# Halving the seams around the feed-forwards of a two-layer conditioned transformer kernel

## The chip, the cores and the metric

The kernel runs on the 8 cores of one Trainium2 chip, four cores on each die. Every core takes one of the 8 sequences and all the weights; no core talks to another. The metric is the device time of the slowest core, in microseconds (us). A measurement of this kernel can tell a change of about 2% from no change.

The engines are named as the profile names them: PE (TensorE, matrix products), PEld (its weight loads), DVE (VectorE), ACT (ScalarE), POOL (GpSimd), SP (SyncE, which issues nearly all DMAs).

## The reference

Each core computes two transformer layers on x of 512 tokens by 512 features, with 16 heads of 32 dimensions. Both layers take shifts, scales and gates from the conditioning vector c.

```
layer 0:  mod = silu(c) @ w_ada + b_ada                      # 6 x 512
          h   = layernorm(x) * (1 + scale_msa) + shift_msa
          x  += gate_msa * (attention(h @ w_qkv) @ w_proj + b_proj)
          h2  = layernorm(x) * (1 + scale_mlp) + shift_mlp
          x  += gate_mlp * (gelu(h2 @ w_fc1 + b_fc1) @ w_fc2 + b_fc2)      # hidden 2048
layer 1:  mod = c @ ada_w.T + ada_b
          h   = rmsnorm(x) * norm1_w * (1 + scale_msa) + shift_msa
          q, k, v = h @ qkv_w.T ; q, k = rmsnorm per head, then 3-d rotary on 30 of 32 dimensions
          x  += gate_msa * (attention(q, k, v) @ proj_w.T + proj_b)
          h2  = rmsnorm(x) * norm2_w * (1 + scale_mlp) + shift_mlp
          x  += gate_mlp * ((silu(h2 @ w1.T) * (h2 @ w3.T)) @ w2.T)        # hidden 1365
```

## The kernel before, in words

**Products.** Every float32 operand of a large product is split into a rounded high part and a remainder, its low part, and a product of two tiles is three matmuls: high by high, low by high, high by low (`three_products`, L579 to L581; `down_product`, L592 to L594; the output projection, L737 to L739). One chunk of the feed-forward is 128 hidden features for all 512 tokens: four tiles of 128 features of the model, so 12 matmuls with 512 moving columns.

**The order of work** is written out by hand: `schedule` returns one list of steps, and each engine walks through the whole list and executes, in that order, its own share of each step. An engine that waits in one step therefore holds up everything behind it in its own queue. Semaphores (`wait_ge`, `then_inc`) tie the engines together.

**Seams.** Between an attention or feed-forward and what follows there is a seam, built by `tail(stage, product)`. There are three: stage 0 (after the attention of layer 0, into its feed-forward), stage 1 (after the feed-forward of layer 0, into the attention of layer 1) and stage 2 (after the attention of layer 1, into its feed-forward). The tokens are four tiles of 128, t = 0 to 3. In a seam stand, for each token tile:

- the last products: `proj` (for stages 0 and 2: c from 0 to 3 as `part`, the last c as `final`, since the last head group comes late) or `last` (stage 1);
- `update`: DVE multiplies the product in PSUM by the gate (L1094), and DVE (L1098) or POOL (L1183, for stage 0 and t = 0 and 2) adds it to x;
- `stats`: in layer 0 DVE computes mean and variance (L971, L973) and POOL four small operations (L1138 to L1142); in layer 1 ACT squares and sums (L786) and POOL does two (L1104, L1106);
- `apply`: ACT writes the normalised tile xn (L792, L795);
- `turn`: PE transposes the tile, four 128x128 transposes (L630).

Then, once for all 512 tokens: `whole` (DVE, L1008) scales and shifts feature tiles 2 and 3, `modulate` (ACT, L852 and L849, two operations for feature tiles 0 and 1 and one for each of 2 and 3; then DVE, L1016, the low parts), and `gate` (DVE, L993). PE's first product waits for the low part of each feature tile (`h_ready`).

Beside this each seam computes the shift, the scale and the gate of what follows: `mod_rows` (PE, L609, then ACT copies the row, L838) and `mod_out` (PE, L619 or L622, then DVE, L980 to L986). In the list before, all three stand behind the last products, among the transposes.

**Behind the seams.** In layer 0 POOL executes `bias`, five operations of 128x512 (L1174 and L1178), once the gate and the normalised tiles exist. The first chunks' results go through ACT (L915 or L918) and DVE (L927, L929), and the same two engines split the next weight pieces into high and low (`split`, L423 and L435). Behind stage 1 stand the products `Q` in token order, each followed by a copy and a square on ACT (L863, L869), a sum on DVE (L1027), the inverse root on POOL (`rms`, L1104 and L1106, 128x16) and the rotation on DVE (`rope`, L468 to L481).

## Time and profile before

| | |
|---|---|
| times of three runs | 504.83, 509.65, 510.71 us |
| median | 509.65 us |
| profiled execution: span of the slowest core (core 7) | 513.8 us |
| profiled execution: spans of the eight cores | 494.4 to 513.8 us |
| PE, DVE, ACT, POOL busy in the span of core 7 | 93%, 56%, 40%, 25% |

The profile is one execution of its own, and its span on the slowest core is the only time of that execution; it lies 4.15 us above the median of the three runs. The cores finish up to 19.4 us apart although they do the same work, and the page shows the slowest. Times in the rows are us from the start of the core's span unless marked ns.

### The profile page before, as it was taken

How to read it: one execution, taken by the hardware profiler on the slowest of the kernel's cores; microseconds unless marked ns; L12 is line 12 of the kernel's file. 1: busy time of each engine (PE TensorE's matmuls, PEld its weight loads, DVE VectorE, ACT ScalarE, POOL GpSimd, SP SyncE). 2: the span in 40 equal slices, each digit the busy share in tenths (PEclk: the TensorE clock that was granted, in tenths of full speed). 3: DMA queues.
4: the chain of work that ended last, by engine and by line, in shares of the span. 5: the costliest groups of instructions: out<-in, count | busy, mean ns of one | idle time of the engine just before them, and what ended most of it. 6: DMA issues, size and time to landing. Idle time of an engine off the chain costs nothing.

```text
span 513.8 us, 6013 instructions; the slowest of 8 cores (494.4 to 513.8 us)
## 1 busy us (share of the span) xinstructions
PE 476.2 (93%) x2204; PEld 298.0 (58%) x2204; DVE 289.3 (56%) x345; ACT 206.0 (40%) x332; POOL 126.3 (25%) x134
## 2 busy tenths in 40 slices
PE   1699899999988999999899788999999989999996
PEld 0476653222555888888568563332226578888874
DVE  2558645868566936543267676776754466512324
ACT  2361155677327323522463334555562663202000
POOL 5430013022153300100349597044210200000000
PEclk9989899999998999999979875788888888899999
DMA  7859831455234382222332315067140424300002
GB/s 213 284 163 225 165 85 42 103 128 163 83 86 160 72 274 104 83 82 82 82 104 82 90 34 125 22 186 183 25 152 13 153 94 136 111 0 1 0 0 83
DMA packets 30759, 54.87 MB, mean 107 GB/s; under 512 B 3637, under 2 KB 4917, under 8 KB 30730
## 3 DMA queue, kind: packets, MB, share of 16 engines
q1 hardware_dynamic: 29722, 54.40, 38.0%
q8 instruction: 18, 0.29, 0.2%
q10 hardware_dynamic: 1008, 0.08, 0.1%
q14 instruction: 11, 0.09, 0.1%
HBM read 40.71 MB, written 1.05 MB: 81 GB/s over the span
## 4 chain that ended last, share of the span: by engine, by line
PE 70%; issue 12%; DVE 5%; POOL 4%; DMA 3%; POOLq 2%; ACT 2%; SPq 1%; DVEq 0%; ACTq 0%
PE psum L579 10%; PE psum L580 9%; PE psum L581 9%; PE psum L704 9%; PE psum L714 7%; PE psum L722 6%; PE psum L686 5%; PE psum L592 3%; PE psum L594 3%; PE psum L593 3%; DMA raw<-in_qk 3%; POOL sinv L1106 2%; PE psum L737 1%; POOLq L1105 1%; PE psum L739 1%
## 5 line engine op out<-in xcount | busy, mean ns | idle before, releaser
L892 ACT ACTIVATE probs<-psum 128x512 f32<-128x512 f32 x128 | 69.5, 596 | 53.2 <-PE psum L704 52.9
L1040 DVE TENSOR_REDUCE row_max<-psum 128x2 f32<-128x1024 f32 x64 | 76.3, 1217 | 25.8 <-PE psum L686 25.4
L579 PE MATMUL psum<-h_high,w_high 128*128 128x512 f32 (+1 forms) x184 | 76.5, 416 | 8.7 <-DVE h_low L1016 8.7
L580 PE MATMUL psum<-h_low,w_high 128*128 128x512 f32 (+1 forms) x184 | 75.1, 408 | 0.0
L581 PE MATMUL psum<-h_high,w_low 128*128 128x512 f32 (+1 forms) x184 | 74.9, 407 | 0.0
L704 PEld LDWEIGHTS psum<-stacks 98*128 98x128 f32 x128 | 21.6, 209 | 56.9 <-ACT probs L892 44.9
L704 PE MATMUL psum<-stacks 98*128 98x512 f32 x128 | 52.5, 492 | 0.0
L579 PEld LDWEIGHTS psum<-h_high,w_high 128*128 128x128 f32 (+1 forms) x184 | 36.4, 198 | 21.1 <-issue 11.4
L592 PE MATMUL psum<-stacks,qk 128*128 128x512 f32 (+1 forms) x108 | 42.7, 395 | 0.2 <-DVE stacks L435 0.2
L594 PE MATMUL psum<-stacks,qk 128*128 128x512 f32 (+1 forms) x108 | 42.5, 393 | 0.0
L593 PE MATMUL psum<-stacks,qk 128*128 128x512 f32 (+1 forms) x108 | 42.5, 393 | 0.0
L581 PEld LDWEIGHTS psum<-h_high,w_low 128*128 128x128 f32 (+1 forms) x184 | 36.5, 199 | 8.3
L580 PEld LDWEIGHTS psum<-h_low,w_high 128*128 128x128 f32 (+1 forms) x184 | 36.6, 199 | 7.5
L435 DVE TENSOR_TENSOR w_low<-raw,w_high 128x2048 fp32r<-128x2048 f32 (+2 forms) x16 | 37.1, 2327 | 3.9 <-ACT w_high L423 3.4
L714 PE MATMUL psum<-probs,values 128*32 128x512 f32 x256 | 37.9, 667 | 0.1
L722 PE MATMUL psum<-probs,ones 128*32 128x512 f32 x256 | 37.8, 666 | 0.0
L1081 DVE TENSOR_TENSOR full<-psum,full 128x512 f32<-128x512 f32 (+1 forms) x11 | 7.6, 691 | 50.1 <-PE psum L581 50.1
L686 PE MATMUL psum<-qk 32*128 32x512 f32 x128 | 28.9, 534 | 5.0 <-DVE row_max L1040 3.1
L918 ACT ACTIVATE full<-psum 128x512 f32<-128x512 f32 (+1 forms) x11 | 6.6, 598 | 62.8 <-PE psum L581 62.8
L579 PE MATMUL psum<-w_high,h_high 128*128 128x512 f32 x64 | 28.0, 437 | 0.7 <-DVE h_low L1016 0.7
L1059 DVE RECIPROCAL full<-full 128x256 f32<-128x256 f32 x12 | 20.8, 1744 | 12.8 <-ACT full L903 12.8
L927 DVE CAST qk<-full 128x512 fp32r<-128x512 f32 (+1 forms) x27 | 12.6, 466 | 26.9 <-ACT full L915 25.9
(131 smaller groups left out, 721.3 us busy)
## 6 DMA issues: line engine op xcount, KB each, us to landing
raw<-in_mod SPq DMA_DIRECT2D x12, 1024.0 KB, 6.5
stacks<-qk SPq DMA_DIRECT2D x96, 128.0 KB, 2.4
raw<-in_a SPq DMA_DIRECT2D x6, 1024.0 KB, 7.0
raw<-in_down SPq DMA_DIRECT2D x6, 1024.0 KB, 7.2
raw<-in_qk SPq DMA_DIRECT2D x4, 1024.0 KB, 11.4
raw<-in_v SPq DMA_DIRECT2D x2, 1024.0 KB, 7.1
raw<-in_proj SPq DMA_DIRECT2D x2, 1024.0 KB, 8.2
raw<-in_g SPq DMA_DIRECT2D x2, 1024.0 KB, 6.5
```

The lines of the kernel that those rows point to most:

```text
L579: pe.matmul(target, sh, mh, start=(i == 0), stop=False)
L580: pe.matmul(target, sh, ml, start=False, stop=False)
L581: mm = pe.matmul(target, sl, mh, start=False, stop=(i == len(terms) - 1))
L592: pe.matmul(acc, hh, wh[0:w, c, :], start=first, stop=False)
L593: pe.matmul(acc, hh, wl[0:w, c, :], start=False, stop=False)
L594: return pe.matmul(acc, hl, wh[0:w, c, :], start=False, stop=final)
L686: mm = pe.matmul(bank[h], qk_high[rows, g, 0, qt * P:(qt + 1) * P], qk_high[rows, g, 1, :], start=True, stop=True)
L704: pe.matmul(bank[4 + h % 2], keys[0:AROWS, g % 2, h, kt * P:(kt + 1) * P], queries[0:AROWS, g % 2, h, :], start=True, stop=True).then_inc( ...
L714: mm = pe.matmul(bank[O_BANK][HD * h:HD * (h + 1), :], values[:, kt, dims], probs[:, kt % 2, h, :], start=(kt == 0), stop=(kt == TT - 1))
L722: mm = pe.matmul(bank[S_BANK][HD * h:HD * (h + 1), :], ones[:], probs[:, kt % 2, h, :], start=(kt == 0), stop=(kt == TT - 1))
L892: act.activation(probs[:, kt % 2, h, :], bank[4 + h % 2], ACT.Exp, scale=SCALE).then_inc(*exped.post((l, g, kt, h)))
L1040: dve.tensor_reduce(row_max[:, g % 2, heads, qt], psum[:, heads, :], AX.X, ALU.max).then_inc(*max_read.post((l, g, qt, pair)))
```

## The change

The tokens of the three seams are handled in two halves of 256 (`PARTS`; the entry into the attention of layer 0 stays whole). `apply`, `turn`, `whole` and `modulate` of the first half come ahead of `stats`, `apply` and `turn` of the second. A half of two feature tiles shares one PSUM bank. The first four chunks of each feed-forward (`EARLY`) run as `up_half`: twice as many matmuls, each with 256 moving columns, the first half's ahead of the second's. In stage 1 the second half is prepared behind the first two Q products. Shift and scale are computed between the last products and the gate inside the first half's modulation. The scratch of `update` moves to `full`, and the natural-order q and k of layer 1 move to `probs[:, 1]`.

```diff
+EARLY = ((("a", 0), ("a", 1), ("a", 2), ("a", 3)), (("a", 0), ("g", 0), ("a", 1), ("g", 1)))
+PARTS = (1, 2, 2, 2)
...
+        whole = [("whole", n, part) for part in range(2)]
+        modulate = [[("modulate", n, part, c) for c in range(DC)] for part in range(2)]
+
+        banks = (0, 2, 4, 1, 3, 5) if stage == 1 else (4, 4, 0, 5, 6, 1)
+        rows = [("mod_rows", l, of, b) for of, b in zip((shift, scale, gate_of), banks)]
+        outs = [("mod_out", l, of, b) for of, b in zip((shift, scale, gate_of), banks[3:])]
         if stage == 1:
 
-            s = [product[0], update[0], product[1], stats[0], update[1], product[2], apply[0], stats[1], update[2], turn[0],
-                 product[3], apply[1], stats[2], turn[1], update[3], apply[2], turn[2], rows[0], rows[1], outs[0], stats[3],
-                 outs[1], apply[3], rows[2], turn[3], outs[2]]
+            s = [product[0], update[0], stats[0], product[1], update[1], stats[1], rows[0], apply[0], product[2], outs[0],
+                 rows[1], update[2], apply[1], product[3], outs[1], update[3], turn[0], turn[1]]
         else:
-            s = [*product, update[0], update[1], stats[0], update[2], stats[1], rows[0], update[3], apply[0], rows[1],
-                 outs[0], stats[2], turn[0], apply[1], outs[1], stats[3], turn[1], apply[2], apply[3],
-                 rows[2], turn[2], turn[3], outs[2]]
-        return s + [("whole", n)] + [("modulate", n, c) for c in range(DC)] + [("gate", l, gate_of)]
+            part, final = product
+            s = [part[0], rows[0], part[1], outs[0], rows[1], final[0], update[0], final[1], update[1], stats[0], stats[1],
+                 part[2], part[3], outs[1], apply[0], final[2], update[2], apply[1], final[3], update[3], turn[0], turn[1]]
+        s += [whole[0], modulate[0][0], stats[2], modulate[0][1], rows[2], apply[2], modulate[0][2], outs[2], stats[3],
+              modulate[0][3], apply[3], ("gate", l, gate_of)]
+        after = [turn[2], turn[3], whole[1], *modulate[1]]
+        if stage == 1:
+            return s, after
+        early = EARLY[l]
+        half = lambda part: [("up_half", kind, l, j, part) for kind, j in early]
+        return s + half(0)[:2] + after + half(0)[2:] + half(1)
...
+            first, second = Q(0, 0), Q(0, 1)
+            s += [first[0], second[0], *after, first[1], second[1]] + [("high", ("v", 1, 0), c) for c in range(DC)]
+            s += [("rms", 0, 0), ("split", ("v", 1, 0), "parts", "dve")] + Q(0, 2)
...
+        def turn_place(s, c, t):
+
+            first = 0 if s % 2 == 0 else 4
+            if PARTS[s] == 1:
+                return first + c, t * P
+            return first + 2 * (t // 2) + c // 2, (c % 2) * (N // 2) + t % 2 * P
...
+                elif kind == "up_half":
+                    what, l, j, side = step[1:]
+                    p = (what, l, j // 4)
+                    w, a = width(l, j), j % 4 * P
+                    if side == 0:
+                        if j % 4 == 0:
+                            wait_split(pe, p)
+                        banks.claim(pe, up_bank(l, what, j), *((activated, (l, j)) if what == "a" else (gated, (l, j))))
+                    _, wh, wl = views(p)
+                    columns = tokens(2 * l + 1, side)
+                    mm = three_products(bank[up_bank(l, what, j)][0:w, columns],
+                                        [(wh[:, c, a:a + w], wl[:, c, a:a + w], h_high[:, c, columns],
+                                          h_low[:, c, columns]) for c in range(DC)],
+                                        (2 * l + 1, side) if (what, j) == ("a", 0) else None)
+                    if side == 1:
+                        mm.then_inc(*up_filled.post((what, l, j)))
...
                     if c >= 2:
-                        act.wait_ge(*whole.at((s, c)))
-                        ins = act.activation(h_high[:, c, :], fulls[c], ACT.Copy)
+                        act.wait_ge(*whole.at((s, side, c)))
+                        ins = act.activation(h_high[:, c, columns], fulls[c][:, columns], ACT.Copy)
                     else:
-                        for target in (fulls[c], h_high[:, c, :]):
-                            ins = act.activation(target, bank[turn_bank(s, c)], ACT.Identity,
+                        for target in (fulls[c][:, columns], h_high[:, c, columns]):
+                            ins = act.activation(target, turned_view(s, side, c), ACT.Identity,
...
-                    dve.wait_ge(*modulated.at((s, c)))
-                    dve.tensor_tensor(h_low[:, c, :], fulls[c], h_high[:, c, :].bitcast(F32), ALU.subtract
-                                      ).then_inc(*h_ready.post((s, c)))
+                    dve.wait_ge(*modulated.at((s, side, c)))
+                    dve.tensor_tensor(h_low[:, c, columns], fulls[c][:, columns], h_high[:, c, columns].bitcast(F32),
+                                      ALU.subtract).then_inc(*h_ready.post((s, side, c)))
```

## Rows read from the trace of the kernel before

**Rows 1.** Span and granted clock of one core that was not the slowest.

```profile
core 0: 494.4 us, clock 0.976
```

**Rows 2.** Timeline, PE, seam 0: projection, first chunk, first down product.

```profile
134.60 0.47 PE L737 MATMUL psum<-w_high,h_high 128*128 128x512 f32 x1
...
145.36 0.39 PE L739 MATMUL psum<-w_high,h_low 128*128 128x512 f32 x1
...
159.27 0.47 PE L579 MATMUL psum<-h_high,w_high 128*128 128x512 f32 x1 [1.52 <-DVE h_low L1016]
...
170.93 0.39 PE L592 MATMUL psum<-stacks,qk 128*128 128x512 f32 x1
```

**Rows 3.** Timeline of core 7, seam 0: what PE does between those products.

```profile
145.68 1.92 PE L609 MATMUL psum<-raw,cond_wide 128*32 128x512 f32 x16
...
147.53 1.05 PE L619 MATMUL psum<-pick,row 128*128 128x1 f32 x8
...
149.32 0.66 PE L630 MATMUL psum<-ident,probs 128*128 128x128 f32 x4 [0.73 <-ACT probs L792]
```

**Rows 4.** Timeline of core 7, seam 0: POOL's statistics, ACT's apply and modulation.

```profile
146.85 0.24 POOL L1138 TENSOR_SCALAR offset<-mv 128x1 f32<-128x1 f32 x1 [3.08 <-DVE mv L973]
...
148.45 0.81 ACT L792 ACTIVATE probs<-x,offset,rstd 128x512 f32<-128x512 f32 x1 [0.98 <-POOL offset L1142]
...
156.92 0.78 ACT L852 ACTIVATE probs<-psum,modT 128x512 f32<-128x512 f32 x1 [0.71 <-PE psum L630]
...
157.60 0.77 ACT L852 ACTIVATE h_high<-psum,modT 128x512 fp32r<-128x512 f32 x1
```

**Rows 5.** Groups by line: xcount | busy us, mean ns | idle before.

```profile
L1016 DVE TENSOR_TENSOR h_low<-probs,h_high 128x512 fp32r<-128x512 f32 x16 | 10.7, 688 | 2.9 <-ACT h_high L852 2.5
...
L903 ACT ACTIVATE full<-psum 128x512 f32<-128x512 f32 x6 | 3.6, 600 | 0.9 <-PE psum L722 0.8
...
L474 DVE TENSOR_TENSOR swapped<-probs,swap 128x256 f32<-128x256 f32 x8 | 3.1, 429 | 0.3
```

**Rows 6.** Timeline behind seam 0: POOL's bias beside DVE and splits.

```profile
163.55 1.91 ACT L423 ACTIVATE stacks<-raw 128x2048 fp32r<-128x2048 f32 x1
...
163.99 7.73 POOL L1178 TENSOR_TENSOR x<-x,gated_bias 128x512 f32<-128x512 f32 x4
164.21 1.63 DVE L929 TENSOR_TENSOR qk<-full,qk 128x512 fp32r<-128x512 f32 x1
...
172.19 2.28 DVE L435 TENSOR_TENSOR stacks<-raw,stacks 128x2048 fp32r<-128x2048 f32 x1
```

**Rows 7.** Timeline of core 7, seam 1 and behind it.

```profile
247.60 0.40 PE L594 MATMUL psum<-stacks,qk 128*128 128x512 f32 x1
...
258.77 0.76 PE L579 MATMUL psum<-w_high,h_high 128*128 128x512 f32 x1 [0.68 <-DVE h_low L1016]
...
264.85 0.69 DVE L1027 TENSOR_REDUCE ssum<-row 128x16 f32<-128x512 f32 x1 [2.93 <-ACT row L869]
...
265.63 2.24 POOL L1104 TENSOR_SCALAR sinv<-ssum 128x16 f32<-128x16 f32 x1 [7.32 <-DVE ssum L1027]
...
286.17 1.70 PE L663 MATMUL psum<-ident,probs 128*128 128x128 f32 x8 [3.59 <-DVE probs L481]
```

**Rows 8.** Cores 0 and 7: stretch, PE, PEld, DVE, ACT, POOL busy, PEclk.

```profile
256.00:260.00 4.00, 3.12 (x7) 1.55 (x8) 2.13 (x3) 3.27 (x6) 3.04 (x1) 0.57 1.04 382
...
256.00:260.00 4.00, 3.32 (x7) 1.36 (x6) 2.82 (x4) 3.57 (x6) 2.31 (x1) 0.50 0.97 299
```

**Rows 9.** Timeline of core 7, seam 2: projection, one square, first chunk.

```profile
388.75 0.55 PE L737 MATMUL psum<-w_high,h_high 128*128 128x512 f32 x1
...
401.21 0.43 PE L739 MATMUL psum<-w_high,h_low 128*128 128x512 f32 x1
...
405.57 0.62 ACT L786 ACTIVATE probs<-x 128x512 f32<-128x512 f32 x1
...
412.47 0.52 PE L579 MATMUL psum<-h_high,w_high 128*128 128x512 f32 x1 [1.31 <-DVE h_low L1016]
```

More of the change, by code:

```diff
@@ L126, in tail @@
             ("update", stage), ("stats", n), ("apply", n), ("turn", n)))
-        rows = [("mod_rows", l, shift, b), ("mod_rows", l, scale, b + 1), ("mod_rows", l, gate_of, b + 1)]
-        outs = [("mod_out", l, shift, b + 2), ("mod_out", l, scale, b), ("mod_out", l, gate_of, b + 3)]
+        whole = [("whole", n, part) for part in range(2)]
+        modulate = [[("modulate", n, part, c) for c in range(DC)] for part in range(2)]
+        banks = (0, 2, 4, 1, 3, 5) if stage == 1 else (4, 4, 0, 5, 6, 1)
@@ L151, in schedule @@
           ("split", ("qk", 0, 0), "dve", "dve", "pool"), ("mod_out", 0, SCALE_MSA, 7), ("turn", 0, 3)]
-    s += [("whole", 0)] + [("modulate", 0, c) for c in range(DC)]
+    s += [("whole", 0, 0)] + [("modulate", 0, 0, c) for c in range(DC)]
     for l in range(2):
@@ L169, in schedule @@
         else:
-            s += [("ones",), ("gate_in", 3)] + [("high", ("v", 1, 0), c) for c in range(DC)]
+            s += [("ones",), ("gate_in", 3)]
             ring = iter([4, 5, 6, 7] * 8)
@@ L238, in schedule @@
         if l == 0:
-            s += tail(1, last)
+            closing, after = tail(1, last)
+            s += closing
         else:
@@ L488, in acc_bank, with turned_view, tokens @@
             return t if s % 2 == 0 else 4 + t
-        def turn_bank(s, c):
-            return c if s % 2 == 0 else 4 + c
+        def turn_place(s, c, t):
[3 more added lines that the diff above has]
+            return first + 2 * (t // 2) + c // 2, (c % 2) * (N // 2) + t % 2 * P
+        def turned_view(s, side, c):
+            b, start = turn_place(s, c, side * TT // PARTS[s])
+            return bank[b][:, start:start + N // PARTS[s]]
+        def tokens(s, side):
+            return slice(side * N // PARTS[s], (side + 1) * N // PARTS[s])
         def up_bank(l, what, j):
@@ L741, in _ @@
                         mm.then_inc(*projected.post((2 * l, t)))
-                elif kind in ("a", "g"):
+                elif kind == "up_half":
[14 more added lines that the diff above has]
+                        mm.then_inc(*up_filled.post((what, l, j)))
+                elif kind in ("a", "g") and (kind, step[2]) not in EARLY[step[1]]:
                     l, j = step[1:]
@@ L1093, in _ @@
                         dve.wait_ge(*biased.at(s))
-                    dve.tensor_tensor(fulls[t], bank[acc_bank(s, t)], gate[:, s % 2, :], ALU.mult
+                    if t >= 2 and adder(s, t - 2) == "pool":
+                        dve.wait_ge(*x_done["pool"].at((s, t - 2)))
+                    dve.tensor_tensor(full[:, t % 2, :], bank[acc_bank(s, t)], gate[:, s % 2, :], ALU.mult
                                       ).then_inc(*acc_read.post((s, t)))
@@ L1097, in _ @@
                         dve.drain()
-                        dve.tensor_tensor(x[:, t, :], x[:, t, :], fulls[t], ALU.add
+                        dve.tensor_tensor(x[:, t, :], x[:, t, :], full[:, t % 2, :], ALU.add
                                           ).then_inc(*x_done["dve"].post((s, t)))
```

56 lines of the change are left out of this document (30 added, 26 removed).

## The prediction

> **What bounds the kernel now.** I read the page's shares of busy time first, then the chain that ended last, then the three seams in the timeline, engine by engine. PE is busy 93% of the slowest core's 513.8 us, and around the feed-forwards the chain runs through PE alone; so a seam is worth what PE loses in it, and inside a seam one must ask what PE waits for. The slowest core is not typical: core 0 has the same work in 494.4 us [rows 1]. I take core 7, which the page shows. Its span lies 4.15 us above the median of the runs; I make the sums as differences in its seams and add them to the median, 509.65.
>
> Seam 0: the projection's 48 matmuls start at 134.60, the last at 145.36, so one of 512 columns takes (145.36-134.60)/47 = 0.229 us. The first chunk starts at 159.27 and the first down product at 170.93 [rows 2]. From projection to down product that is 36.3 us, for 96 such matmuls (22.0). Between them PE does other things the seam cannot do without: three mod_rows at 0.96 each (1.92 for two), two mod_outs at 1.05 (the gate's is as long) and four transposed tiles at 0.66 [rows 3], together 8.7 with the gate's. That leaves 5.6 us of waiting and of slower clock. This is all that a better order could win here. Seam 2: from 388.75 [rows 9] to the end of 96 matmuls (first chunk from 412.47, 48 at (401.21-388.75)/47 = 0.265) it is 36.8 with 0.35 of waiting at the start; the work is 25.4 and, stretched like the matmuls (8.7 x 0.265/0.229), 10.0 of mods and transposes: about 1.4 is lost. Seam 1: last product at 247.60, first Q at 258.77 [rows 7], 10.9 us with 7 to 8 of other PE work in it. But there PE isn't what ends last afterwards: the transposes at 286.17 wait for DVE's rotation, which hangs on POOL's inverse roots, and those on the first sum at 264.85 [rows 7]. What counts at seam 1 is when that sum starts.
>
> **The common effect on PE.** Four of the six mod operations of stages 0 and 2 move ahead of the last finals. They hold PE 4.0 us (0.96+1.05+0.96+1.05) while the finals wait; the same work is merely done earlier. The real difference is order: after the move one half can be modulated while the other is normalised. Eight half chunks are 96 matmuls of 256 columns in place of 48 of 512. No row shows 256 columns. The weight load that goes with each takes part of the time; the nearest rows are the 512-column spacing, 0.229, and the four transposes of 128 columns in 0.66, at most 0.165 each [rows 2, 3]. Half of 0.229 is 0.115, the floor, and 0.165 the ceiling; I take 0.12, nearer the floor, because a 128-column spacing of 0.165 contains the pipeline's end. Extra: 96 x 0.005 = 0.5 us a feed-forward, at most 4.8. By the Trainium skill (TensorE: Matmul & The Clock Gate, Back-to-back issue gap) 256 columns need 262 cycles, 0.109 us at 2.4 GHz, against 0.216 for 512; by that estimate the extra would be 0.1 us a feed-forward.
>
> **Half operations elsewhere.** DVE takes 0.429 for 256 columns against 0.688 for 512 [rows 5]: splitting costs 0.17 a pair. ACT's copy of 512 is 0.60; its half lies between 0.30 and 0.60, I take 0.40, and for the PSUM operation with bias, whose starts are 0.68 apart [rows 4], 0.45.
>
> **Seam 0, step by step.** (Clock times continue core 7's.) PE: part 0 to 136.7, shift row 137.6, part 1 139.7; the shift's mod_out needs ACT's copy, which sits behind the last head's split in ACT's queue, so it ends 141.2; scale row 142.2, finals 0 and 1 143.6, parts 2 and 3 147.7, scale out 148.7, finals 2 and 3 150.1, turns 0 and 1 151.4. DVE ends update 3 at 151.7. Now the first half: ACT has feature tile 0 at 152.4 and tile 1 at 153.3; DVE's whole (0.5 each) ends 152.75, low 0 at 153.2, then stats 2 (0.95 with its variance) 154.15, low 1 154.6. POOL needs 1.6 us per tile from mean to apply [rows 4]: 155.9. ACT's queue holds apply 2 ahead of modulate 2 and 3, so these wait: apply 2 ends 156.75, modulate 2 157.15, low 2 157.6, stats 3 158.6, low 3 159.05, gate 159.75. PE starts its first products at 155.05, 4.2 us earlier than before, but stops for lows 2 and 3 and then for the gate, whose bank the second chunk takes: two half chunks are done at 161.2. Then turns 2 and 3 (apply 3 ends 161.15) to 162.45, and PE has 24 half matmuls, to 165.35. The second half without hindrance: whole to 163.5, lows at 163.95, 164.8, 165.2, 165.65: just in time, and the four chunks end 171.1 against 170.93.
>
> Two costs come on top. POOL's bias used to run beside DVE work that had slack: its four adds took 7.73 us, 1.93 each, and DVE's L929 beside it took 1.63 instead of 0.69, so each holds the other up by about 1 us [rows 5, 6]. It starts when apply 3 and the gate are done, at 161.2, so it now lies on the second half's lows. These then come near 164.3, 166.0, 167.7 and 168.1, each behind an add; PE ends the chunks at 172.8. By the Trainium skill (SBUF — State Buffer, SBUF: two separate sides) VectorE with two SBUF inputs and GpSimd exclude each other for a whole instruction; by that rule the lows would pay and the PSUM-fed whole wouldn't, as I placed it, and the rows above agree in size. And the first down product needs its weights split, which starts behind the first chunk's activation: gelu 0.7, ACT's high 1.91, DVE's low 2.28 [rows 6]. Chunk 0 used to be complete 8.2 us before the down product; now, with its halves apart, 4.3 us: 168.6+0.7+1.9+2.3 = 173.6. Before, this was covered by three more chunks; now it is next to last in line. Seam 0: 173.6-170.9 = +2.7 us. Bounds: -1 if half operations are at their floors and POOL comes late, +5.5 if the half matmuls cost 0.14.
>
> **Seam 2.** Statistics are on ACT: 0.62 and a 0.19 readout for each square [rows 9]; no bias. PE ends finals 406.0, turn 1 407.3 (before, the finals ended 401.4). ACT then is the bound: modulate 0 408.3, stats 2 409.15, modulate 1 410.05, gate row 410.65, apply 2 411.4, modulate 2 411.8, stats 3 412.6, modulate 3 413.0: 5.7 us in a row. PE waits 2.25 for the gate's row (its mod_out stands ahead of the products) and 0.65 for low 3 and the gate; from 414.2 it is covered. Four chunks end 427.2 against 412.47+48x0.265+0.3 = 425.5. Net +1.9, rounded for half matmuls at this clock; bounds -1 and +5.
>
> **Seam 1.** Finals at 250.1 (two rows and an out are ahead), scale out 251.1; DVE's three mod operations, 0.65, stand ahead of update 3, which ends 253.3; whole 254.4; lows 254.85, 255.6, 257.3, 258.5. Q(0,0) ends 259.2, Q(0,1) 262, turns 2 and 3 263.2. ACT's queue now holds the second half's modulation ahead of the first square: modulate 3 at 265.85, square 266.5, sum from 266.55 against 264.85: +1.7. ACT's four copies of the v weights (2.19 us) stand behind the squares too, so DVE's split ends 272.5, and the second sum and first rotation start 2.2 later than before. POOL's first root no longer meets DVE's split (L1104 took 2.24 there [rows 7]), which gives back its own delay but not the rotation's. +2.2 at full clock. All cores drop to the lower of the two clock levels here: the granted clock is 0.57 and 0.50 in 256 to 260, of which 0.50 is 1.2 GHz [rows 8], after PE had been busy in pieces. In the new order PE has 2.3 us without work ahead of the gate's mod_out, so the drop should stay; in a stretch to 260 it would cost the mod_out 0.85 more and six Q matmuls 0.2 each, and the wait behind: +2.3. The old order paid for its drop in Q(0,0) too. Between +2.2 and +4.5 I take +3.3; bounds 0 and +6. Earlier loads by SP (behind mod_rows) win nothing: no product in a seam waits for one.
>
> **Sum.** 2.7+3.3+1.9 = 7.9; 509.65+7.9 = 517.5 us. Nothing behind the seams takes it up, since PE is full in both feed-forwards, and behind seam 1 the chain of rotations is the bound.
>
> **Rivals.**
> A, the other side: the first half's early start pays. If modulate 2 and 3 don't lose their 3.3 us (153.3 to 156.4 and on) behind apply 2 and stats 3, the half chunks run from 155 without a stop and all of seam 0's 5.6 us but the mods' is won: -4; seam 2's loss of 1.4 goes: -1.5 with a tenth from earlier mods; seam 1 breaks even with a slightly earlier update, -0.5. Sum -6, 503.6. It decides at the point where apply 2 ends before 154.5. For it: the products' first matmul does come 4 us earlier. Against: POOL's 1.6 us and DVE's 0.95 for stats 2 stand in series behind update 2 in either kernel.
> B, a wash: the halves cost their 0.5 us and the rest cancels, bias and split stay hidden: +1 to +3, 511.5.
> C, the clock: PE's sparse 10 us in seams 0 and 2 drop it to the lower level and it stays there through the half chunks: 24 half matmuls at 0.23 instead of 0.12 and two turns cost 3 us more at each: 523.5. For it: seam 1's rows. Against: in seam 0 before, the first chunks ran at full spacing after an equally long gap. This is also the Trainium skill's rule (TensorE: Matmul & The Clock Gate, HAM oscillation): gaps between bursts of matmuls send the clock to half; the trace agrees at seam 1 [rows 8].
>
> **How the numbers follow.** My forecast, +4 to +12, has 0.52, of it 0.17 above 519.8; A 0.17, of it 0.05 below 499.5; B 0.15; C 0.16, above 519.8. About 2% (10.2 us) is what a measurement of this kernel can tell from no change, so faster 0.05, slower 0.17+0.16 = 0.33, same 0.62. Range: 504 leaves out 0.10 of A, 524 leaves out 0.08 of C and the top.
>
> **What would show it.** In the changed profile: first half matmul of seam 0 about 4 us earlier in relation to the projection's start, then two stops before 161; L1016 of the second half longer than 0.43 beside L1178; the first down product 39 us behind the projection's start (36.3 before) with a wait for DVE's L435; spacing of 256-column matmuls near 0.12; in seam 2 ACT without a gap between turn 1 and modulate 3, and 38.5 us where it was 36.8; at seam 1, from the last L594 to L663, 39.6 us where it was 38.6, on top of 2.3 us more ahead of that L594 (two rows and an out, less the two transposed tiles that stood between the products). Wrong it would be if ACT's half operations took nearer 0.3, or if the second half were ready long before PE asks.

## The result, and the profile after

The changed kernel took 525.66 us in the median of five executions (521.40 to 526.36), the kernel before 510.71 (504.83 to 516.52) beside it: a ratio of 1.032, 95% interval 1.023 to 1.041, slower. The forecast was 517.5, its range ended at 524. Ratios here and below leave out executions more than 1.5% above the fastest of their kernel and those in which the cores of one die all ran late at a lower clock.

Cores first, as [rows 1] did for before: span and mean granted clock of the profiled execution (524.62 us).

```profile
core 0: 500.4 us, clock 0.966
core 1: 511.0 us, clock 0.946
core 2: 520.5 us, clock 0.928
core 3: 500.7 us, clock 0.966
...
core 6: 522.8 us, clock 0.918
core 7: 502.9 us, clock 0.973
```

Cores 0 and 3 carry the change and nothing else: 500.4 us against 494.4 in [rows 1], +6. Cores 1, 2 and 6 carry something more, and core 6 sets the time. To see where, I cut each core's span at fixed matmuls. In us, undisturbed cores unless said:

| stretch | before | after |
|---|---|---|
| first scores to first projection, layer 0 | 61.5 (core 3: 66.0) | 61.5 (core 1: 73.6, cores 2 and 6: 80.8) |
| first projection to first down product (seam 0) | 36.2 to 36.9 | 38.6 to 39.0 |
| first to last down product, layer 0 | 76.2 | 79.2 |
| last down product to first rotated transpose (seam 1) | 38.1 to 39.1 | 38.0 to 39.6 |
| projection to first down product, layer 1 (seam 2) | 43.9 (cores 0, 2, 4) | 44.4 (cores 0 to 3) |
| first projection of layer 0 to the end | 359.0 to 360.1 (cores 0, 2, 4) | 364.6 to 366.9 (cores 0 to 3, 7) |

The biggest difference, 19.3 us, stands in the first line, ahead of every seam, in code that is the same in both kernels. Windows of the changed kernel there, cores 0 and 6 (columns as in [rows 8], the granted clock third from the right):

```profile
76.00:80.00 4.00, 4.00 (x24) 1.18 (x24) 2.90 (x3) 1.89 (x5) 4.00 (x4) 1.00 0.00 0
...
80.00:84.00 4.00, 4.00 (x25) 1.28 (x24) 2.45 (x2) 2.13 (x4) 0.23 (x1) 1.00 0.19 68
```

```profile
76.00:80.00 4.00, 4.00 (x18) 1.15 (x20) 1.68 (x3) 1.74 (x4) 4.00 (x4) 0.56 0.00 0
...
80.00:84.00 4.00, 4.00 (x16) 0.99 (x12) 1.49 (x2) 1.08 (x2) 0.09 (x1) 0.50 0.19 68
```

On core 6 TensorE drops to the lower level (0.50, that is 1.2 GHz) at 76.5 us and stays there for 44 us; on core 0 it doesn't. Busy PE says nothing here: 4.00 of 4.00 in both, yet 25 matmuls against 16. Core 3 of the kernel before has the same drop, 10 us long.

The slowest core of the kernel before, core 7, has another disturbance, and the table leaves it out: its attention in layer 0 took 61.5 us like the others', but from the first projection to the end it took 379.2 us. Cores 7 and 0 of the kernel before:

```profile
340.00:344.00 4.00, 4.00 (x23) 1.23 (x16) 3.85 (x4) 1.39 (x4) 0.00 (x0) 0.81 0.86 259
```

```profile
340.00:344.00 4.00, 4.00 (x28) 1.27 (x24) 2.69 (x6) 2.37 (x6) 1.29 (x1) 1.00 0.57 160
```

In layer 1 core 7 has a granted clock of 0.81: its attention there takes 77.4 us against 68.4 on core 0, its seam 2 49.5 against 43.9. Core 6 of the kernel before shows the same. The profiled execution of the changed kernel has no core like that, but the one of its second run has six; no run explains the 0.81.

Now seam 0 of core 7, which answers to [rows 2 to 6]. TensorE:

```profile
152.58 0.66 PE L661 MATMUL psum<-ident,probs 128*128 128x128 f32 x4 [0.20 <-ACT probs L837]
153.17 1.07 PE L636 MATMUL psum<-raw,cond_wide 128*32 128x512 f32 x8
155.75 1.12 PE L649 MATMUL psum<-row,pick 128*128 128x512 f32 x2 [1.51 <-ACT row L883]
...
159.54 0.39 PE L606 MATMUL psum<-h_high,w_high 128*128 128x256 f32 x1 [1.96 <-DVE h_low L1065]
160.71 0.39 PE L606 MATMUL psum<-h_high,w_high 128*128 128x256 f32 x1 [0.55 <-DVE h_low L1065]
...
161.77 0.28 PE L606 MATMUL psum<-h_high,w_high 128*128 128x256 f32 x1
161.89 0.28 PE L607 MATMUL psum<-h_low,w_high 128*128 128x256 f32 x1
...
162.85 1.04 PE L661 MATMUL psum<-ident,probs 128*128 128x128 f32 x8
167.75 0.39 PE L606 MATMUL psum<-h_high,w_high 128*128 128x256 f32 x1 [0.64 <-DVE h_low L1065]
169.16 0.39 PE L606 MATMUL psum<-h_high,w_high 128*128 128x256 f32 x1 [0.80 <-DVE h_low L1065]
175.05 0.50 PE L619 MATMUL psum<-stacks,qk 128*128 128x512 f32 x1 [0.59 <-DVE stacks L450]
```

ScalarE, and what stands beside it on GpSimd and VectorE, same core:

```profile
155.09 0.61 ACT L883 ACTIVATE row<-psum 128x512 f32<-128x512 f32 x1
157.91 0.81 ACT L837 ACTIVATE probs<-x,offset,rstd 128x512 f32<-128x512 f32 x1 [2.22 <-POOL offset L1193]
158.63 0.70 ACT L896 ACTIVATE h_high<-probs 128x256 fp32r<-128x256 f32 x2
162.10 0.82 ACT L837 ACTIVATE probs<-x,offset,rstd 128x512 f32<-128x512 f32 x1 [2.76 <-POOL offset L1193]
```

```profile
159.41 0.69 DVE L1018 BATCH_NORM_STATS2 stats<-x 128x6 f32<-128x512 f32 x1
...
164.99 4.46 DVE L1065 TENSOR_TENSOR h_low<-probs,h_high 128x256 fp32r<-128x256 f32 x4
...
163.45 5.37 POOL L1229 TENSOR_TENSOR x<-x,gated_bias 128x512 f32<-128x512 f32 x4
```

The first half's third and fourth blocks (L896) are ready to be copied at 155.7 but stand behind an application that waits 2.22 us for GpSimd; TensorE waits for them at 159.54 and 160.71. The fourth tile's statistics (L1018, 159.41) stand behind those blocks' lows, so the application of that tile is late too, and with it the whole second half. Its four lows take 4.46 us beside GpSimd's additions; alone one takes 0.43.

Seam 1 of core 7, for [rows 7]:

```profile
263.83 0.60 ACT L910 ACTIVATE probs<-psum 128x512 f32<-128x512 f32 x1 [0.41 <-PE psum L608]
266.56 0.60 ACT L910 ACTIVATE probs<-psum 128x512 f32<-128x512 f32 x1 [2.12 <-PE psum L608]
...
269.86 0.64 ACT L916 ACTIVATE row<-probs 128x512 f32<-128x512 f32 x1
...
292.21 1.94 PE L693 MATMUL psum<-ident,probs 128*128 128x128 f32 x8 [6.39 <-DVE probs L496]
```

The first query row is copied at 263.83, its square comes at 269.86, and TensorE waits 6.39 us for the rotation where it waited 3.59 in [rows 7].

### The profile page after: what moved, and what is told of

Its sections match the earlier page's. It is cut to its first block, busy times and chain, and to the rows that moved or that the text cites. A ratio compares the mean times of both kernels' runs of the same rounds, so it can differ in the third digit from the quotient of the medians.

```text
span 522.8 us, 6251 instructions; the slowest of 8 cores (500.4 to 522.8 us)
## 1 busy us (share of the span) xinstructions
PE 478.1 (91%) x2300; PEld 297.3 (57%) x2300; DVE 291.0 (56%) x363; ACT 208.9 (40%) x350; POOL 123.1 (24%) x134
## 4 chain that ended last, share of the span: by engine, by line
PE 69%; issue 13%; DVE 7%; POOL 4%; DMA 3%; POOLq 2%; ACT 1%; DVEq 1%; SPq 1%; ACTq 0%
PE psum L734 9%; PE psum L606 9%; PE psum L607 8%; PE psum L608 8%; PE psum L744 7%; PE psum L752 7%; PE psum L716 5%; DMA raw<-in_qk 3%; PE psum L619 3%; PE psum L621 3%; PE psum L620 3%; POOL sinv L1157 2%; PE psum L767 2%; DVE row_max L1089 1%; PE psum L769 1%
## 5 line engine op out<-in xcount | busy, mean ns | idle before, releaser
L606 PE MATMUL psum<-h_high,w_high 128*128 128x512 f32 (+2 forms) x216 | 81.6, 378 | 10.6 <-DVE h_low L1065 10.6
L607 PE MATMUL psum<-h_low,w_high 128*128 128x512 f32 (+2 forms) x216 | 78.9, 365 | 0.0
L608 PE MATMUL psum<-h_high,w_low 128*128 128x512 f32 (+2 forms) x216 | 78.8, 365 | 0.0
L734 PE MATMUL psum<-stacks 98*128 98x512 f32 x128 | 56.8, 528 | 0.0
L606 PEld LDWEIGHTS psum<-h_high,w_high 128*128 128x128 f32 (+1 forms) x216 | 41.6, 193 | 20.0 <-issue 8.6
L607 PEld LDWEIGHTS psum<-h_low,w_high 128*128 128x128 f32 (+1 forms) x216 | 41.9, 194 | 7.0 <-issue 0.7
L608 PEld LDWEIGHTS psum<-h_high,w_low 128*128 128x128 f32 (+1 forms) x216 | 41.7, 193 | 6.7
L744 PE MATMUL psum<-probs,values 128*32 128x512 f32 x256 | 40.9, 716 | 0.1
L716 PE MATMUL psum<-qk 32*128 32x512 f32 x128 | 31.7, 571 | 5.1 <-DVE row_max L1089 3.6
L716 PEld LDWEIGHTS psum<-qk 32*128 32x128 f32 x128 | 12.1, 208 | 27.5 <-issue 16.4
```

The lines of the kernel that those rows point to most:

```text
L606: pe.matmul(target, sh, mh, start=(i == 0), stop=False)
L607: pe.matmul(target, sh, ml, start=False, stop=False)
L608: mm = pe.matmul(target, sl, mh, start=False, stop=(i == len(terms) - 1))
L716: mm = pe.matmul(bank[h], qk_high[rows, g, 0, qt * P:(qt + 1) * P], qk_high[rows, g, 1, :], start=True, stop=True)
L734: pe.matmul(bank[4 + h % 2], keys[0:AROWS, g % 2, h, kt * P:(kt + 1) * P], queries[0:AROWS, g % 2, h, :], start=True, stop=True).then_inc( ...
L744: mm = pe.matmul(bank[O_BANK][HD * h:HD * (h + 1), :], values[:, kt, dims], probs[:, kt % 2, h, :], start=(kt == 0), stop=(kt == TT - 1))
```

## The experiments

Unless said otherwise each ran in five rounds, kernels of one group beside the same runs of the kernel before. The groups ran on different chips (3 and 1 on one, 2 and 5 on another, 4 on a third), so times of different groups compare less well than times inside one. "Undisturbed" are cores with neither the drop in layer 0's attention nor the clock of 0.81 in layer 1.

**Group 1: which seam.** The changed kernel again; one with all three seams whole and in the old order; one with only seam 1 halved; one with only the two seams into feed-forwards halved. Edit, for all:

```
-PARTS = (1, 2, 2, 2)
+PARTS = (1, 1, 1, 1)      # whole; (1, 1, 2, 1): seam 1; (1, 2, 1, 2): feed-forwards
```

(with the old step lists where a seam is whole).

> The changed kernel unaltered, timed again beside the others. Theory 1 (two parts): on a core without a disturbance the change costs 6 us, 500.4 against 494.4; the other 9 us of the measured 15 come from the metric, the slowest of 8 cores, because in some executions one or more cores run 27 to 44 us of layer 0's attention at a granted clock of 0.50, ahead of everything that was changed, and this comes by chance in either kernel. Then the ratio here is anywhere between 1.01 and 1.04, the fastest core of each run is 500 to 501 us against 494 to 495, and runs of the kernel before show cores 10 to 20 us above their fastest about as often. Theory 2: the change itself brings that stretch; then the ratio is 1.03 again and the kernel before has cores over 508 us much more rarely than this one.

> The changed kernel with all three seams whole again and in the old order; what is left of the change is the scratch of update in full instead of probs and the q and k of layer 1 in probs half 1. Theory 1: fastest core within 0.5 us of the kernel before, ratio between 0.98 and 1.02, with single cores 10 to 20 us above the fastest in some runs. Theory 2 (the change of buffers or of the seams brings the half-clock stretch): if it is the buffers, this one shows it as often as the changed kernel; if it is the seams, it never does.

> Only the seam between layer 0's feed-forward and layer 1's attention is halved. Theory 1: fastest core +3.1 us (from the stretches of the two traces: down products +3.0, gap -5.4, Q to first transposes +5.5), so 497.5. A rival for this seam: its loss is only the clock, which the old order pays too; then +1 or less.

> Only the two seams into the feed-forwards are halved. Theory 1: fastest core +3.1 us (+2.5 at layer 0, +0.6 at layer 1), so 497.5, and the sum of this and of the seam-1 variant equals the changed kernel's +6 within 1 us. Rival: the two parts are not additive, because a later seam's slack takes up an earlier loss; then one of them alone gives about +6.

| kernel | us, median (range) | ratio, interval | first projection to end | first query row to first rotated transpose |
|---|---|---|---|---|
| before | 515.33 (504.57 to 520.96) | | 359.0 to 360.1 | 26.3 to 27.4 |
| changed again | 525.31 (522.40 to 535.91) | 1.037, 1.027 to 1.046 | 366.6 (core 1) | 33.0 to 33.4 |
| all whole | 520.78 (519.82 to 532.60) | 1.029, 1.022 to 1.036 | 362.5 to 363.3 | 29.2 to 30.3 |
| seam 1 halved | 520.66 (519.51 to 523.19) | 1.029, 1.017 to 1.041 | 362.0 to 363.1 | 31.7 to 32.9 |
| feed-forwards halved | 526.24 (515.55 to 536.97) | | 366.3 to 366.9 | 29.2 to 31.4 |

The stretches add up: 3.4 us that even whole seams keep, 3.7 from the feed-forwards' halves, -0.5 to -0.2 from seam 1's: 6.6 to 6.9 of the 7. Halving seam 1 costs nothing; something else of the change does, in what stayed: the places of buffers and a changed order behind the first query rows. The times themselves say less, since in each of these profiles the slowest core is a disturbed one, by the drop in layer 0 or by the 0.81 in layer 1. The ratios say less still: they compare with the 3 executions of the kernel before, out of 11, that had hardly a disturbed core; the plain medians of changed and before stand at 1.019.

**Group 2: the v copies, and the clock.** I first blamed ScalarE's copies of the v weights, which the change puts behind the squares:

```
-            s += [("ones",), ("gate_in", 3)]
+            s += [("ones",), ("gate_in", 3)] + [("high", ("v", 1, 0), c) for c in range(DC)]
```

> The changed kernel with ScalarE's four copies of layer 1's v weights put back ahead of the first squares of the layer 1 query and key rows, where the kernel before has them; everything else of the change stays. Theory (the copies' place behind the squares costs the 3 us): the stretch from the first layer 1 query row product to the first transpose of the rotated rows falls from 31.7-33.3 us to 28.5-30 us, and the stretch from the first projection matmul of layer 0 to the end falls on an undisturbed core from 366.7 to about 363.5 us. Rival (the late release of the raw slots or the moved buffer of the rotated rows is the cause): both stay within 0.5 us of the changed kernel's. Ratio to the kernel before 1.015 to 1.03.

> No seam is halved, the order of the seams is that of the kernel before, and the four copies of the v weights stand where it has them too; what stays of the change is only the places of the buffers (the rotated query rows in the second half of the probabilities' buffer, the updates in a pair of buffers). If the order of the copies made all of the 3.4 us that the whole-seam kernel kept: first query row to first rotated transpose 26.3-27.4 us, first projection to end 359-360.1 us on undisturbed cores, a ratio of 1.00 within its interval. If the buffers make it: 29.2-30.3 and 362.5-363.3 us, ratio 1.005 to 1.03.

Measured 31.4 to 33.1 us in the one (515.08 us) and 28.9 to 30.1 in the other (522.06 us): under 0.4 us of change. The theory fell; by its own terms the buffers were left.

For the clock, dense matmuls go where TensorE waits for the first exponentials:

```
                 s += [("scores", l, g, kt, 0), ("scores", l, g, kt, 1)]
+                s += [("warm", 2)] if (l, g) == (0, 0) and kt < 2 else []
+    # warm: pe.matmul(bank[S_BANK], qk_high[:, 0, 0, 0:P], qk_high[:, 0, 1, :], start=True, stop=True)
```

and the same behind scores 2 and 3, eight in all.

> The changed kernel with eight added matmuls of 128x128x512 (their product is overwritten) among the first scores of layer 0's attention, where TensorE waits for the exponentials. Theory (the fall of the granted clock at 76.5 us comes from how thinly TensorE works just there): no core shows 0.50 between 76 and 122 us, first scores to first projection 61.5 to 63.5 us on all eight cores, mean of the slowest core 8 to 14 us lower than the changed kernel's 524, unless the 0.81 clock of layer 1 sets it. Rival (the clock falls for a reason that is not this stretch's work): some cores still show 70 to 81 us in that stretch, and the time stays at 522 to 527 plus up to 1.

> The kernel before with the same eight added matmuls. Where the thin stretch is the cause of the clock's fall, its slowest core falls too, from some 512 to 505 on the mean, ratio 0.98 to 0.995, and the changed kernel with them stands 6 to 8 us above it. Where it isn't: ratio 1.00 to 1.005.

Measured: 508.53 us for the changed kernel and 502.61 for the one before, against 515.15 of the kernel before without them. First scores to first projection is 62.9 us on all sixteen profiled cores, and none of them shows the 0.81 in layer 1 either; whether the matmuls prevent that too, or it stayed away by chance as in three profiles without them, is open. Core 2 of the kernel before with them, same windows as above:

```profile
76.00:80.00 4.00, 4.00 (x22) 2.05 (x22) 2.82 (x3) 2.64 (x5) 3.79 (x4) 1.00 0.61 220
...
80.00:84.00 4.00, 4.00 (x26) 1.50 (x18) 2.09 (x2) 1.49 (x3) 2.49 (x3) 1.00 0.00 0
```

With 1.4 us more work the slowest core ends 12 us earlier. Between the two kernels with it stand 5.9 us: that is the price of the change itself. All kernels from here on carry the eight matmuls.

**Group 3: squares and bias.** Beside the buffers one more order was left: the change puts both first query rows ahead of both squares, so on ScalarE the first square stands behind the second row's copy, which waits for TensorE.

```
-            s += [first[0], second[0], *after, first[1], second[1]]
+            s += [*first, *second]                               # all whole
+            s += [*first, ("rms", 0, 0), *second, *after]        # halved
```

> No seam halved, the v copies early, the eight added matmuls of the kernel before with them, and in addition the two first squares of layer 1 each right behind the copy of its own row, as the kernel before has them; of the change only the places of the buffers are left. New theory (the first square waits behind the second row's copy, which waits for TensorE: 1.9 us on the chain square, sum, GpSimd's root, rotation): first query row to first rotated transpose 26.3 to 28.1 us, as in the kernel before with the added matmuls, against 28.9-30.1 us with the squares late; time within 0.3% of that kernel's 502.6 us. Rival (the buffers cost it): 28.9-30.1 us stays and the time is 504.5 to 506 us.

> The changed kernel with the eight added matmuls, and with each of the two first squares right behind its copy, VectorE's first sum right behind the first square, and the second half's modulation behind the second square. Theory: the stretch from the first query row to the first rotated transpose falls from 31.7 us to 27.5-29.5 us, and the time from 508.5 us to 504.5-506.5 us. Rival (the chain there is held by the second half's lows and the v split on VectorE, not by the squares): it stays at 31 us or more, time 508 us.

The first settles it. ScalarE with the squares late (core 0, all whole, v copies early), then early:

```profile
262.71 0.60 ACT L927 ACTIVATE probs<-psum 128x512 f32<-128x512 f32 x1
265.45 0.60 ACT L927 ACTIVATE probs<-psum 128x512 f32<-128x512 f32 x1 [2.13 <-PE psum L624]
265.94 0.62 ACT L933 ACTIVATE row<-probs 128x512 f32<-128x512 f32 x1
```

```profile
265.07 0.60 ACT L934 ACTIVATE probs<-psum 128x512 f32<-128x512 f32 x1
265.70 0.63 ACT L940 ACTIVATE row<-probs 128x512 f32<-128x512 f32 x1
...
287.69 1.41 PE L711 MATMUL psum<-ident,probs 128*128 128x128 f32 x8 [3.62 <-DVE probs L514]
```

3.23 us from copy to square against 0.63, and first query row to rotated transpose is back at 26.3 to 28.1 us; the time is 504.00 us, within 0.3% of the 502.61 of the kernel before with the added matmuls; the ratio to the kernel before without them, whose disturbed executions it leaves out, is 0.998 (0.995 to 1.002). All ratios below are to that kernel too. The buffers cost nothing that these stretches show. In the changed kernel the early squares gain less, 31.7 to 30.1 us and 507.37 us: the second half's modulation and the v copies then hold VectorE's split (2.29 us at 272.51), which stands ahead of the rotation.

> Only the seam into layer 1 halved, both seams into feed-forwards whole; the v copies and the squares early; the eight added matmuls. If halving that seam gains once the squares aren't held up: last down product of layer 0's first eight (end of the first feed-forward's down products) to first rotated transpose 34.5-37 us with 79.1 us of feed-forward ahead of it, against 39.4 and 76.2 us in the kernel before with the added matmuls: time 500 to 502.5 us, ratio to the kernel before 0.99 to 1.00. If the lows and the modulation of the second half hold the rotation up: 504 to 506 us.

501.95 us, ratio 0.995 (0.991 to 0.998). First down product to rotated transpose is 114.0 to 115.6 us, in the kernel before with the added matmuls 113.9 to 118.2: halved with the order mended, seam 1 breaks even or better. The spread of the kernel before goes with how long the clock is at 0.50 at this seam: 113.9 us on the core without such a drop, 118.2 on the two where it lasts 13.6 us.

> The kernel with the early squares, and GpSimd's bias additions of layer 0's feed-forward moved from right behind the seam to the seventh chunk. Theory (the lows of the second half take 4.46 us beside them instead of 4 times 0.41): first projection to first down product falls from 38.7 us to 37.0-37.8 us, the time by 0.9 to 1.7 us against the kernel with the early squares alone. Rival (the down weights' late split sets the first down product anyway): down product at most 0.4 us earlier.

No test: first down product 38.6 to 39.2 us as before (505.34 us). GpSimd runs ahead of the list, the additions began where they had.

```profile
163.84 5.39 POOL L1237 TENSOR_TENSOR x<-x,gated_bias 128x512 f32<-128x512 f32 x4
```

**Group 4: seam 0.** A real delay, and the order on ScalarE and VectorE (three rounds for the first):

```
+                    if step[1] == 1:
+                        pool.wait_ge(*activated.at((0, 3)))          # bias_wait
```
```
-        s += [whole[0], modulate[0][0], stats[2], modulate[0][1], rows[2], apply[2], modulate[0][2], outs[2], stats[3],
-              modulate[0][3], apply[3], ("gate", l, gate_of)]
+        s += [whole[0], modulate[0][0], modulate[0][1], stats[2], stats[3], modulate[0][2], modulate[0][3], rows[2],
+              apply[2], outs[2], apply[3], ("gate", l, gate_of)]      # reorder
```

> The kernel with the early squares and the eight added matmuls, where GpSimd now waits for the fourth chunk's activation ahead of its four bias additions; without a wait they began at 163.8 us as before wherever their step stood, so moving the step tested nothing. Theory (the additions stretch the lows of the second half): the four lows fall from 3.6-4.5 us to 1.7 us, the second half's first matmul comes 1 to 2 us earlier, and first projection to first down product falls from 38.9 to 37.0-37.9 us. Rival (something else, the in-order queue of ScalarE, sets the second half): the lows get shorter and the first down product moves by under 0.5 us.

> The kernel with the early squares and the eight added matmuls; at both seams into feed-forwards the last two blocks of the first half's modulation now stand ahead of the third token tile's application on ScalarE, and the fourth tile's statistics ahead of their lows on VectorE. Theory (the loss at seam 0 comes from the first half's last blocks queued behind an application that waits 2.2 us for GpSimd's offset, and the fourth statistics behind them): the first half's third step starts at 156-157 us instead of 160.5, the turn of tiles 2 and 3 at 160.5-162 instead of 163.8, the second half at 165-167 instead of 168.7; first projection to first down product 38.9 us to 35.5-37.5 us, time 1.5 to 3.5 us under 507.4. Rival (TensorE's own work at 0.12 us a matmul and the down weights set it): at most 0.6 us.

> The same, and the first down weights of layer 0 split ahead of the second half's modulation instead of behind the first activation. If the 0.59 us wait for these weights ahead of the first down product is what is left: 0.4 to 1 us less than the reordered kernel; if the 1.90 us copy pushes the second half's modulation back on ScalarE: 0.5 to 1.5 us more.

> Both seams into feed-forwards halved and reordered with the early down weights, the seam into layer 1 whole as in the kernel before, the eight added matmuls. If the reordered halves gain against whole seams: first projection to first down product 34.5-36 us against 37.0, projection of layer 1 to its first down product 43-43.7 against 43.9-45.2, time 499.5 to 502 us, under the kernel before with the added matmuls (502.6). If not: 503 to 505 us.

| kernel | seam 0 | seam 2 | us | ratio, interval |
|---|---|---|---|---|
| early squares | 38.6 to 39.4 | 44.4 to 45.3 | 507.37 | 1.006, 1.001 to 1.011 |
| bias waits | 36.7 to 38.0 | 44.4 to 45.3 | 505.74 | 1.004, 0.999 to 1.008 |
| reorder | 36.5 to 36.8 | 46.4 to 47.8 | 506.12 | 1.007, 1.002 to 1.011 |
| reorder, down weights early | 38.1 to 40.6 | 46.3 to 47.6 | 508.92 | 1.012, 1.005 to 1.019 |
| feed-forwards only, as the last | 38.1 to 40.5 | 46.3 to 46.5 | 508.12 | 1.011, 1.004 to 1.018 |

Lows of the second half with the additions held back, and without, in the new order (core 2 of each):

```profile
165.47 0.42 DVE L1072 TENSOR_TENSOR h_low<-probs,h_high 128x256 fp32r<-128x256 f32 x1
166.39 1.28 DVE L1072 TENSOR_TENSOR h_low<-probs,h_high 128x256 fp32r<-128x256 f32 x3 [0.49 <-ACT h_high L906]
```

```profile
160.27 4.72 DVE L1076 TENSOR_TENSOR h_low<-probs,h_high 128x256 fp32r<-128x256 f32 x4
...
159.00 5.38 POOL L1240 TENSOR_TENSOR x<-x,gated_bias 128x512 f32<-128x512 f32 x4
```

Both causes are real: the additions cost 1.3 us in the median, the queue's order 2.2. At seam 2 the same reordering costs 2 to 2.5 us, since there the statistics are ScalarE's own work: both now stand ahead of its copy of the gate's row, and TensorE waits 3.34 us for that row (core 2) where it waited 2.12.

```profile
401.56 1.12 PE L655 MATMUL psum<-row,pick 128*128 128x512 f32 x2 [3.34 <-DVE h_low L1076]
```

The down weights can't be moved ahead of the second half without loss: their lows then lie in VectorE's queue ahead of its modulation.

```profile
162.58 3.39 DVE L458 TENSOR_TENSOR stacks<-raw,stacks 128x2048 fp32r<-128x2048 f32 x1 [3.63 <-ACT stacks L446]
166.07 0.99 DVE L1068 TENSOR_SCALAR probs<-psum,modT 128x256 f32<-128x256 f32 x2
```

**Group 5: all that was mended.** Seam 0 halved with the reordering and the held-back additions, seam 1 halved with early squares and v copies, seam 2 whole.

> What the runs so far point to: the eight added matmuls; seam 0 halved with the last two blocks of the first half's modulation ahead of the third application and the bias additions held back until the fourth activation; the seam into layer 1 halved with early squares and early v copies; the seam into layer 1's feed-forward whole, as before. If the two gains at seam 0 add (2.2 us of the order, 1.2 us of the additions) against the changed kernel's 38.9 us: first projection to first down product 35.2-36.2 us where whole seams show 36.2-36.9 us, time 500.5 to 502 us, 0.5 to 1.5 us under the kernel before with the added matmuls. Rival (TensorE's 48 products in halves at 0.12 us a piece, and the clock, take the rest back): 36.5 us or more, and a time equal to that kernel's or above it.

> The kernel before with the eight added matmuls once more, for comparison on the same chip: 502 to 503.5 us, no core with a fall of the clock in layer 0's attention, first scores to first projection 62.9 us on all cores.

500.34 us (497.56 to 501.53) against 503.03 (501.68 to 503.80, and one execution at 552.83). Seam 0 falls to 34.3 to 35.6 us, 35.6 in the median, where whole it has 35.9 to 36.9; the two gains add, since 38.9 less 1.3 and 2.2 is 35.4. Core 3:

```profile
158.68 0.81 ACT L865 ACTIVATE probs<-x,offset,rstd 128x512 f32<-128x512 f32 x1 [1.99 <-POOL offset L1221]
160.32 0.81 ACT L865 ACTIVATE probs<-x,offset,rstd 128x512 f32<-128x512 f32 x1 [0.83 <-POOL offset L1221]
...
172.34 0.50 PE L641 MATMUL psum<-stacks,qk 128*128 128x512 f32 x1 [0.59 <-DVE stacks L472]
```

The fourth tile's application now follows the third's by 1.64 us where the changed kernel has 4.19 (157.91, 162.10). This is the fastest kernel of the study. The 2.7 us come from single groups of seven executions, in which the ranges don't overlap; part of them is seam 1, from first down product to rotated transpose 114.1 to 114.2 us on all cores against 114.4 to 118.2. The rest against 515 us came with the eight matmuls.

## Why the prediction was wrong

**The step that failed** is the first paragraph's "I make the sums as differences in its seams and add them to the median". The sum of the seams was 7.9 us; measured on undisturbed cores it is 7.0 (359.5 to 366.5), and 5.9 between the two kernels without the clock's drop. What it was added to didn't hold still. The metric is the slowest of eight cores, and two disturbances hit some of the cores in either kernel: the drop to 0.50 in layer 0's attention (up to 19.3 us) and the 0.81 in layer 1 (some 20 us). Of the 97 executions of the kernel before in the groups, 69 hold a core more than 14 us above an undisturbed one, 126 of 776 cores. In the changed kernel's 11 executions 11 do, 37 of 88 cores. So 15.0 us (525.66 less 510.71) come apart like this: 6.7 the undisturbed core (494.3 to 501.0); 3.4 that the slowest core stands 22.9 above it in the changed kernel's median execution and 19.5 in the other's, which may be chance; and 4.9 that the five executions of the kernel before were lucky ones, its median over the groups being 515.5. The profile had the clues, and I read it only for the seams: core 3 of the kernel before took 66.0 us for the attention stretch where the others took 61.5, and core 7, from which I took the rows, ran layer 1 at 0.81. Rival C was about the clock, but in seams 0 and 2, where it didn't stay low. That the sum of the seams came within two microseconds is in part luck: one of its three terms has the wrong reason, one the wrong size.

**Seam 0: the sum right, a cause missed.** Predicted +2.7, 39.0 from projection to down product; measured +2.4, 38.6 to 39.0. The start 4 us earlier (measured 4.8), both stops before 161, the lows beside the additions and the last wait, for the down weights, came as written; a 256-column matmul takes 0.12. That modulate 2 and 3 wait behind apply 2 stood there as a time, not as a cost: held back additions give 1.3, the order 2.2, and with both the seam gains. The down weights do end last, as written, with a wait of 0.59 us, but only because the first chunk ends late; moved early they cost more. Rival A named the right point for its gain, with the wrong condition: apply 2 needn't end earlier, the blocks need only stand ahead of it.

By the Trainium skill (SBUF — State Buffer, SBUF: two separate sides) an instruction of VectorE with both inputs in SBUF and one of GpSimd that reads SBUF shut each other out for their whole length; the runs agree in size, 1.28 us for three lows without the additions and 4.72 for four with them.

**Seam 1: the size right, the reason wrong.** Predicted +3.3, of it 2.3 ahead of the last down product's end; measured 3.1, but 3.0 ahead of it. For the rest I blamed the second half's modulation and the v copies in front of the square. They hold it up, but the change of order "both rows, then both squares" costs 2.0 to 2.6 us by itself, with no seam halved; I read that line of the diff as part of the halving. Moving the v copies back alone gave nothing. The drop to the lower clock at this seam, half of my range, is real but not on every core: from first down product to rotated transpose the changed kernel takes 117.1 to 117.2 us on the three cores without it and 118.7 to 118.8 on the five with it, the kernel before 114.4 to 115.4 with a drop of 3.4 to 6.8 us on all eight.

**Seam 2: over-sized.** Predicted +1.9, measured +0.5 on cores at the full clock. ScalarE works without a pause from 401.0 to 405.8 on core 7, as written, and TensorE's wait ahead of the gate's row was 2.12 us, against 2.25. But that is its only wait there; the stop of 0.65 for the third low and the gate didn't come. And what it replaces was a little larger at the full clock: on core 4 of the kernel before TensorE's two main waits are 1.43 and 0.28 us, on core 7, at 0.81, 1.31 and 0.17. Core 7 of the changed kernel, then core 4 of the kernel before:

```profile
404.07 1.38 PE L649 MATMUL psum<-row,pick 128*128 128x512 f32 x2 [2.12 <-DVE h_low L1065]
```

```profile
398.96 0.47 PE L579 MATMUL psum<-h_high,w_high 128*128 128x512 f32 x1 [1.43 <-DVE h_low L1016]
...
400.18 0.50 PE L579 MATMUL psum<-h_high,w_high 128*128 128x512 f32 x1 [0.28 <-DVE h_low L1016]
```

## What to carry to other kernels

In an engine that works in order, an instruction that waits delays everything ready behind it: before halving a stage, list for each engine what stands behind each wait, and put ready work first. A step list's order binds an engine only through its waits, so moving a step of an engine that has nothing between moves nothing. When the metric is the slowest of many cores, cut every core's span at fixed instructions first: a difference on the slowest may lie in code that nobody touched.

## What the runs showed of the hardware

The granted clock can drop in a stage where TensorE counts as fully busy: at 76.4 to 78.8 us of the span, among matmuls of 98, 32 and 128 rows in short groups, it fell to 0.50 for 7 to 44 us on some cores and not on others with the same instructions. Eight dense matmuls (1.4 us) at its start kept this stretch at 62.9 us on all 96 profiled cores of the twelve kernels that had them; of the 64 profiled cores without them 14 show the drop. Another 14 of the 64 had 142 to 144 us at 0.81 in layer 1, and none of the 96. The kernel before got 12.5 us faster with the matmuls, and no run shows how much of that is the one disturbance and how much the other. The Trainium skill (TensorE: Matmul & The Clock Gate, A second HAM failure mode: psum-queue depth-cycling) has a kernel in which the engine's micro-idles between groups of matmuls let the clock go back and forth between its two levels. The trace agrees in that the drop comes in a stage of short matmul groups with no long wait; here the clock stays low for up to 44 us, and with denser work at the start it did not fall on any of the 96.

Why it comes on some cores only is open, and so is whether the change makes it more frequent: 11 of 11 executions against 69 of 97 (counting both disturbances) says yes, but the kernel with all seams whole has such a core in 6 of 6, so the halves aren't needed for it, and the changed kernel with nothing but its v copies moved, behind that stage and on another chip, had a core that late in 2 of 6.
